# Vertical blur across the half seam: four half-width products per distance, or one product on a stacked corner tile

**Profiler page.** One profiled execution on the slowest core, in us unless ns is written; L12 is line 12 of the kernel. 1 busy time (PEld: TensorE's weight loads), 2 busy tenths in 40 slices (PEclk: granted clock), 3 DMA queues, 4 the chain that ended last, 5 costly groups with the idle time before them and its releaser, 6 DMA issues. The chain is left out here.

```text
span 13867.3 us, 273095 instructions
## 1 busy us (share of the span) xinstructions
PE 11626.6 (84%) x55136; PEld 9572.0 (69%) x55136; DVE 11023.1 (79%) x17719; ACT 7508.2 (54%) x16033; POOL 9015.8 (65%) x9767
## 2 busy tenths in 40 slices
PE   3778979798897979889797997979799797989955
PEld 2657767677676767767676776767677676767744
DVE  1228979798897979879797997979799797978978
ACT  5445646565565656556465665656566564654411
POOL 0117757677676757767576776757677575757767
PEclk9889989899998989999898998989899898999976
DMA  5547666665666666666666666666666565666610
GB/s 152 152 125 197 182 163 184 170 184 165 189 184 167 187 165 187 168 182 188 164 184 169 184 175 174 185 165 184 169 183 184 165 186 165 184 168 162 161 34 29
DMA packets 3172461, 2310.60 MB, mean 167 GB/s; under 512 B 136784, under 2 KB 2911952, under 8 KB 3172304
## 3 DMA queue, kind: packets, MB, share of 16 engines
q1 hardware_dynamic: 3172432, 2310.29, 60.2%
HBM read 2010.04 MB, written 427.66 MB: 176 GB/s over the span
## 5 line engine op out<-in xcount | busy, mean ns | idle before, releaser
L733 PE MATMUL ps_conv<-x_parts,taps 128*128 128x512 f32 x21504 | 5367.5, 405 | 532.2 <-ACT images L603 450.1
L733 PEld LDWEIGHTS ps_conv<-x_parts,taps 128*128 128x128 f32 x21504 | 4102.7, 193 | 1603.6 <-issue 530.3
L424 POOL TENSOR_TENSOR pair_sum<-images 128x512 f32 (+1 forms) x3072 | 3206.8, 1058 | 1608.9 <-DVE ps_b L856 1190.2
L428 POOL TENSOR_TENSOR pair_sum<-pair_sum,gauss 128x512 f32<-128x512 f32 x3072 | 3938.1, 1290 | 42.7
L720 PE MATMUL ps_edge<-y_parts,band 128*128 128x512 f32 x10400 | 2784.2, 416 | 455.9 <-issue 224.5
L708 PE MATMUL ps_blur<-b_parts,band 128*128 128x512 f32 x6144 | 2525.8, 411 | 359.8 <-DVE b_parts L860 353.3
L720 PEld LDWEIGHTS ps_edge<-y_parts,band 128*128 128x128 f32 x10400 | 1971.7, 198 | 901.0 <-issue 435.9
L856 DVE TENSOR_TENSOR ps_b<-ps_b,pair_sum 128x512 f32<-128x512 f32 x3072 | 2143.0, 698 | 296.3 <-POOL pair_sum L428 206.9
L871 DVE TENSOR_TENSOR ps_blur<-ps_blur,gauss 128x512 f32<-128x512 f32 x3072 | 2069.1, 687 | 60.1 <-PE ps_blur L710 58.0
L709 PE MATMUL ps_blur<-b_parts,band 128*128 128x256 f32 x6144 | 1769.2, 288 | 0.0
L710 PE MATMUL ps_blur<-b_parts,band 128*128 128x256 f32 x6144 | 1766.5, 288 | 0.0
(11 more groups left out here) (131 smaller groups left out, 12000.6 us busy)
## 6 DMA issues: line engine op xcount, KB each, us to landing
taps<-tap_table SPq DMA_DIRECT2D x1024, 896.0 KB, 7.5
x_raw<-in_x SPq DMA_DIRECT2D x1024, 256.0 KB, 3.5
out<-result SPq DMA_DIRECT2D x1024, 256.0 KB, 2.9
halo<-halo_rows SPq DMA_DIRECT2D x1024, 170.0 KB
tap_beyond<-tap_table SPq DMA_DIRECT2D x576, 224.0 KB, 5.0
taps<-tap_beyond SPq DMA_DIRECT2D x1024, 126.0 KB
x_stream<-in_x SPq DMA_DIRECT2D x496, 256.0 KB, 3.5
seam<-in_x SPq DMA_DIRECT2D x496, 256.0 KB, 5.5
```

Source lines behind the costliest of these rows:

```text
L424: pool.tensor_tensor(pair_sum[:, d - 1], slot(i, u, -d), slot(i, u, d), ALU.add).then_inc(sums, 1)
L428: pool.tensor_tensor(pair_sum[:, d - 1], pair_sum[:, d - 1], gauss[:, d], ALU.mult).then_inc(weighted, 1)
L733: nc.tensor.matmul(ps_conv[:, u], taps[:, u, tp * K + d], x_parts[:, u, xp, :, d:d + W], start=(j == 0 and d == 0), stop=False)
```

**Starting point.**

| | us |
|---|---|
| measured, median of 3 | 13873.39 |
| the profiled execution | 13869.05 |
| its span in the profile | 13867.3 |
| TensorE (PE) busy | 11626.6 (84%) |
| VectorE (DVE) busy | 11023.1 (79%) |
| GpSimd (POOL) busy | 9015.8 (65%) |
| ScalarE (ACT) busy | 7508.2 (54%) |
| L708, full-width products of the vertical blur, x6144 | 2525.8 |
| L709 and L710, half-width products, x6144 each | 1769.2 and 1766.5 |
| L535, rounding of the blurred rows, x1024 | 611.9 |

**Computes.**

```python
x = x + _L0_conv_ref(_gn(x), w1, b1, w2, b2)
x = x + _L1_conv_ref(_gn(x))

def _L1_conv_ref(x):            # K = 7, HALF = 3
    edge = (gx ** 2 + gy ** 2).mean(axis=1, keepdims=True)   # gx, gy: Sobel
    ...
    sigma = SIGMA_MIN + (SIGMA_MAX - SIGMA_MIN) * edge
    g = jnp.exp(-offs ** 2 / (2.0 * sigma[..., None] ** 2))
    g = g / g.sum(axis=-1, keepdims=True)
    out = (_shift_stack(xp, W, axis=3) * g).sum(axis=-1)     # along the row
    out = (_shift_stack(op, H, axis=2) * g).sum(axis=-1)     # down the column
    return out
```

**Change tried.** The two half-width products for each part (high and low) and distance go. ScalarE copies 32 rows on each side of the seam, of the high part and of the low part, into one tile `corner` of 128 partitions by 512 columns, of which the rest stays zero, and TensorE multiplies it with one stacked band matrix per distance. The high rows are copied behind the rounding, the low rows once VectorE has written them. The finished-signal of all three distances comes behind the corner products, which follow the six full-width ones.

```diff
-        band = sb("band", [P, N_BANDS, 3, P], F32R)
+        band = sb("band", [P, N_BANDS, 2, P], F32R)
+        corner = sb("corner", [P, HALVES, W], F32R)
...
                 need(act, vblur_mm, 3 * b)
                 nc.scalar.activation(b_parts[:, 0], ps_b, ACT.Copy).then_inc(b_high, 1)
+                alone(act.wait_ge(b_high, b + 1), "act")
+                nc.scalar.activation(corner[0:Q, 0], b_parts[0:Q, 0, 1].bitcast(F32), ACT.Copy)
+                nc.scalar.activation(corner[P - Q:P, 1], b_parts[P - Q:P, 0, 0].bitcast(F32), ACT.Copy
+                                     ).then_inc(corner_high, 1)
+
+            def corner_lows(b):
+
+                alone(act.wait_ge(b_low, b + 1), "act")
+                nc.scalar.activation(corner[Q:2 * Q, 0], b_parts[0:Q, 1, 1].bitcast(F32), ACT.Copy)
+                nc.scalar.activation(corner[P - 2 * Q:P - Q, 1], b_parts[P - Q:P, 1, 0].bitcast(F32), ACT.Copy
+                                     ).then_inc(corner_low, 1)
 
             def row_sums(s, c, rows):
...
                         measure_stream(n, i, 1, 4 * n + 1)
                     if back:
+                        corner_lows(b)
                         copy_centre(b + 1, i, 1)
...
                         round_blurred(b + 1)
                     if front:
                         move_moments(n)
+                    if back:
+                        corner_lows(b + 1)
+                    if front:
                         if ahead:
                             round_x(n + 1, 1)
                         round_y(n, 0)
...
-            def banded(ps, kind, parts):
-
-                last = None
-                for j, part in enumerate(parts):
-                    nc.tensor.matmul(ps[:, :, :], band[:, kind, 0], part, start=(j == 0), stop=False)
-                    nc.tensor.matmul(ps[:, 0], band[:, kind, 1], part[:, 1], start=False, stop=False)
-                    last = nc.tensor.matmul(ps[:, 1], band[:, kind, 2], part[:, 0], start=False,
-                                            stop=(j == len(parts) - 1))
-                return last
...
                 pe.wait_ge(b_low, b + 1)
                 for d in range(PAD):
                     pe.wait_ge(gathered, PAD * b + d + 1)
-                    banded(ps_blur[:, d], BLUR + d, (b_parts[:, 0], b_parts[:, 1])).then_inc(vblur_mm, 1)
+                    for hl in range(2):
+                        nc.tensor.matmul(ps_blur[:, d], band[:, BLUR + d, 0], b_parts[:, hl], start=(hl == 0),
+                                         stop=False)
+                pe.wait_ge(corner_high, b + 1)
+                pe.wait_ge(corner_low, b + 1)
+                for d in range(PAD):
+                    nc.tensor.matmul(ps_blur[:, d], band[:, BLUR + d, 1], corner[:, :, :], start=False,
+                                     stop=True).then_inc(vblur_mm, 1)
...
+    inside, above, below = kinds(rows - cols), kinds(P + rows - cols), kinds(rows - cols - P)
+    for kind in range(N_BANDS):
+        out[:, kind, 0] = inside[kind]
+        if kind >= BLUR:
+            for at in (0, Q):
+                out[at:at + Q, kind, 1] = above[kind][0:Q]
+            for at in (P - 2 * Q, P - Q):
+                out[at:at + Q, kind, 1] = below[kind][P - Q:P]
```

More of the change, by code:

```diff
@@ L29 @@
 PAD = K // 2
+Q = 32
 HALVES = H // P
@@ L157, in build @@
         b_low = sem("b_low")
+        corner_high = sem("corner_high")
+        corner_low = sem("corner_low")
         vblur_mm = sem("vblur_mm")
@@ L240, in _ @@
         def _(sp):
-            sp.dma_start(images[:, 0:N_BANDS * 3 * P], bands).then_inc(const_in, 16)
+            sp.dma_start(images[:, 0:N_BANDS * 2 * P], bands).then_inc(const_in, 16)
             sp.dma_start(w2_in[:, :], w2_laid).then_inc(mlp_in, 16)
@@ L691, in _ @@
             act.wait_ge(const_in, 16)
-            nc.scalar.activation(band.ap().rearrange("p a b c -> p (a b c)"), images[:, 0:N_BANDS * 3 * P],
+            nc.scalar.activation(band.ap().rearrange("p a b c -> p (a b c)"), images[:, 0:N_BANDS * 2 * P],
                                  ACT.Copy).then_inc(bands_ready, 1)
@@ L837, in _ @@
             pe.wait_ge(constants, 3)
-            pe.wait_ge(cleared, 5)
+            pe.wait_ge(cleared, 6)
             x_means(0)
@@ L1138, in _ @@
             nc.vector.memset(halo[:, :, :, :].bitcast(F32), 0.0).then_inc(cleared, 1)
+            nc.vector.memset(corner[:, :, :].bitcast(F32), 0.0).then_inc(cleared, 1)
             nc.vector.memset(y_parts[:, :, :, :, :].bitcast(F32), 0.0).then_inc(cleared, 1)
@@ L1143, in _ @@
             nc.vector.memset(images[:, SLOTS * ROWP:Y_LEN], 0.0).then_inc(cleared, 1)
-            dve.wait_ge(cleared, 5)
+            dve.wait_ge(cleared, 6)
             statistics(0, 0)
@@ L1154, in _bands @@
     cols = np.arange(P)[None, :]
[L1155 to L1163, removed]
+    out = np.zeros((P, N_BANDS, 2, P), np.float32)
+    kinds = lambda dist: [2.0 * (dist == 0) + (abs(dist) == 1), -2.0 * (dist == 0) - (abs(dist) == 1),
+                          1.0 * (dist == 1) - (dist == -1), 2.0 * (dist == 1) - 2.0 * (dist == -1)
+                          ] + [1.0 * (abs(dist) == d) - 2.0 * (dist == 0) for d in range(1, PAD + 1)]
+    inside, above, below = kinds(rows - cols), kinds(P + rows - cols), kinds(rows - cols - P)
[6 more added lines that the diff above has]
+                out[at:at + Q, kind, 1] = below[kind][P - Q:P]
     half = C // 2
```

**Effect.** New time over old: 1.1177, so slower.

The changed kernel took 15508.94 us (median of four runs, 15502.53 to 15514.05) against 13873.72 us; the ratio is 1.1177, with a 95% interval of 1.1157 to 1.1196. That is 1635 us, or 3.4 us on each of the 480 steps in which front and back run together. The granted clock of TensorE fell from 0.934 to 0.848 over the span.

What follows compares the result with a forecast made beforehand. It took VectorE's step over two channels, 22.6 us, as the pace; 650 us on 448 streaming steps, 20 on 32 without and some 10 for the last batch made 13873 + 680, about 14550 us, between 14330 and 14720.

Steps and rivals of the forecast that it cites:

- the place and the way: ScalarE's stretch before the copy of the second channel's centre; the added copies there pass their time to VectorE's wait.
- the saving of 1.4 us a step: TensorE's vertical blur: 12 full-width units fall to 9, 0.70 us a channel, 1.4 us a step, landing in TensorE's wait.
- the four copies add 1.45 us a step to VectorE's wait: ScalarE before the second channel's centre copy: four small copies and a result wait, about 1.45 us, all passed to VectorE.
- its two terms: On ScalarE: four copies of 256 columns, 0.3 us start to start, 1.2 us; the wait on its own result, 0.20 more.
- the pair for the second channel falls into slack: ScalarE's small copies for the second channel fall into its slack before VectorE's next need; no cost was put on them.

**Why the prediction was wrong.**

The change made the kernel 11.8% slower (13873.72 to 15508.94 us), and its main cause is that the small ScalarE copies for the corner tile stand in front of work that the other engines wait for. With the copies alone added to the kernel before, all products left as they were, it took 1.0747 of the time before; with the new products alone and no copies, 1.0075. With the copies kept, but the first channel's moved behind the copy of the second channel's centre, and TensorE kept busy in its waits with products whose results are thrown away, the time was 1.0157. The prediction named the place and the way, and forecast about 14550 us, 4.9%. Two of its steps failed: a term that was too small, and a path that it put at nothing.

**That TensorE isn't the bound and that the saving of 1.4 us a step lands in its wait: held.** Nine products with no copies gained nothing. They cost 0.75%, because the first distance was signalled after seven full-width products, where it had been after the time of four, and VectorE waited 0.48 us a step for it, against 0.05 before.

**That the four copies add 1.45 us a step to VectorE's wait: right in kind, too small.** The copies were put at 0.3 us from start to start, on the thought that they overlap as the large ones do. They take 0.42 us and start 0.43 us apart, 1.7 us for the four and not 1.2, and the waits for the rounding and for the low part add 0.22 and 0.12 us, where the prediction had 0.20 for both (its two terms make 1.4 us, not 1.45). From the rounding to the copy of the second channel's centre went from 3.32 to 5.51 us. Nearly all of it reached VectorE, at two places and not at one: the wait for the centre copy rose from 0.84 to 2.15 us a step, and that for the squared edges, which stand behind the first two copies, from 0.21 to 0.97. Together that is 2.1 us more and not 1.45. (VectorE's other wait for ScalarE's queue, for the rounding, which the prediction passed over, stayed at 0.8 us.) This term alone is what is left when TensorE's clock is held up: 1.0679, where the prediction had 1.049. The Trainium skill, "ScalarE: Activation LUTs", section "What ACT_TABLE_LOAD costs", gives an activation with immediate scale and bias 0.186 us and 0.833 ns a column, and lets the next one overlap it by about 0.093 us. By it a copy of 256 columns would take 0.40 us and the next would start 0.31 us on, both estimates; the trace has 0.42 and 0.43, so the length agrees and the overlap doesn't.

**That the pair for the second channel falls into slack, and that TensorE can only wait for free: this is the step that was wrong outright.** The prediction followed VectorE and ScalarE and put the way round through TensorE at nothing. The first channel's copies push back the sums of the group mean, and the first two of the second channel's stand in front of the copy of the mean: from the rounding to that copy it was 0.49 us and became 1.59. So TensorE waited 2.23 us ahead of the mean's products and 1.65 behind them in the step looked at, against 0 and 0.46 before. Behind these waits its granted clock was 0.50, 1.2 GHz, and ten Sobel products took 3.88 us in place of 2.57 (4.41 on average over the steps). The blur of the second channel came that much later, with all its signals behind the corner products, and VectorE waited 1.65 us a step for it, where its waits on blur products had been 0.05 in all. When TensorE was given unused products in those waits, the Sobel products took 2.59 us, that wait fell to 0.01, and the ratio went from 1.1177 to 1.0679. The Trainium skill, "TensorE: Matmul & The Clock Gate", section "HAM oscillation — how this bites in real kernels", tells of a loop whose waits between bursts put the clock back to half rate each time round; the trace agrees, with 0.50 granted in the slice behind the waits.

**The two causes don't simply add, and the late signals are what joins them.** The table has, for each kernel, us a step on average over the steps between 1660 and 12000 us: VectorE's waits for ScalarE (centre copy and squared edges), the time of ten Sobel products, and VectorE's waits on the blur products of each channel.

| kernel | ratio | for ScalarE | ten Sobel products | blur, first channel | blur, second |
|---|---|---|---|---|---|
| before | 1 | 1.05 | 2.57 | 0.05 | 0 |
| changed | 1.1177 | 3.12 | 4.41 | 0 | 1.65 |
| before, with the copies added | 1.0747 | 3.12 | 3.40 | 0 | 0.26 |
| changed, without the copies | 1.0075 | 1.04 | 2.57 | 0.48 | 0 |
| changed, TensorE's waits filled | 1.0679 | 3.13 | 2.57 | 0 | 0.01 |
| changed, signals early | 1.0802 | 3.14 | 4.09 | 0 | 0.42 |
| changed, first copies moved | 1.0776 | 1.03 | 4.22 | 0.64 | 1.80 |
| changed, moved and filled | 1.0157 | 1.04 | 2.57 | 0.74 | 0.01 |

With the copies added to the kernel before, the clock fell too, though in fewer of the steps, and each distance was signalled after its own products: VectorE lost 0.26 us a step. With the corner products put back behind their own distance in the changed kernel ("signals early"), the Sobel products stayed slow, but it lost only 0.42. With late signals and a full clock it lost 0.01 for the second channel. So for the second channel's blur the low clock costs much only when the signals are late, and the late signals only when the clock is low. The first channel's blur has a price of its own for late signals at full clock, 0.48 us a step with no copies.

**Place or amount of work: it was the place.** Moving the first channel's copies behind the centre copy brought the waits for ScalarE back to those of before, but the time only to 1.0776, since the blur products of both channels were then waited for, 2.44 us a step, most of it behind TensorE's wait and its low clock. With TensorE's waits filled as well, the second channel's wait fell to 0.01 and the time to 1.0157. What is left, 0.74 us a step, stands before the first channel's blur, where 0.48 was seen with the late signals alone. Where the rest of it comes from is not shown; that the unused products hold TensorE up themselves is a guess that no run tested. The second channel's copies, which stayed in their place, leave no wait on the blur products behind that place.

**What to carry to other kernels.**

Before work is moved from one engine to another that looks idle on average, read which of the receiver's operations the bound engine waits for, and price what stands in front of them with the time from start to start of operations of that small size, not with the overlap of large ones. Then follow the delay once round the loop: here it came back through TensorE, whose longer wait halved its clock and made the next products late. Saving products of an engine that isn't the bound paid nothing here, and gathering all signals at the end of a batch took away the slack that would have hidden a slow stretch.

**What the runs showed of the hardware that was not expected.**

Copies of 32 partitions by 256 columns on ScalarE took 0.42 us and started 0.43 us apart, whereas copies of 128 by 512 took 0.60 and let the next operation start 0.50 us on. Half the columns and a quarter of the partitions thus saved about 0.07 us of pace. Why the small ones don't overlap is open.

TensorE's clock fell to 1.2 GHz behind quite short waits: with the copies alone, in one step, 0.48 us idle, four products of two columns each (0.61 us), and 1.65 us idle, and ten full-width products took 4.09 us, with 0.59 and 0.55 granted in the two slices of 2 us in which they lay. It didn't fall each time: of that kernel's steps with waits of about 0.5 and 1.65 us, the ten took 3.9 to 4.1 us in 108 and 2.6 in 100. With the products alone, whose waits there were 0.19 and 0.96 us in one step, they took 2.57 in every step. Unused products in the same places kept the clock at 1.00 in the step looked at.
